# Where an attention kernel makes its modulation rows and loads its first rows

## What was changed

The row products, and the VectorE work that turns them into `mrow`, move from set-up to the attention block: on TensorE between the first pair's transposes and its first projection, on VectorE behind the first `split`. `wmod` arrives in two parts, and only its first 512 columns and the first batch's rows are loaded ahead of set-up's end; the rest of `wmod` follows the first batch, and the second batch's rows and the `gate` weights are loaded in the attention block. `wmod` and two helper tiles now lie in the space of the buffers `A`. The second batch's moments go ahead of `k_sum` and `sum_k`. In the loop, batch 0 takes four tiles of moments a turn and batch 1 three, so that the last turn has the root chain without moments.

```diff
+    A_all = sb("A", [P, 2, 4, 4, P])
+    A = [A_all[:, n, :, :, :] for n in range(2)]
+    flat = A_all[:, :, :, :, :].rearrange("p n a h l -> p (n a h l)")
+    wmod = flat[:, 0:EC * 6 * E].rearrange("p (c m) -> p c m", c=EC)
+    sT = LG[:, NT - 1, 0:EC * B].rearrange("p (c b) -> p c b", c=EC)
...
             @block.sync
             def _(sp):
                 sp.dma_start(cT[:, :, :], c_d).then_inc(small_in, 16)
-                sp.dma_start(wmod[:, :, :], wmod_d).then_inc(small_in, 16)
-                sp.dma_start(gate[:, :, :], gate_d).then_inc(small_in, 16)
-                for n in range(2):
-                    sp.dma_start(X1[:, n * TB:(n + 1) * TB, :], x_t[:, n * TB:(n + 1) * TB, :]).then_inc(x_in[n], 16)
-                sp.wait_ge(small_in, 48)
+                sp.dma_start(wmod[:, :, 0:4 * P], wmod_d[:, :, 0:4 * P]).then_inc(small_in, 16)
+                sp.dma_start(X1[:, 0:TB, :], x_t[:, 0:TB, :]).then_inc(x_in[0], 16)
+                sp.dma_start(wmod[:, :, 4 * P:6 * E], wmod_d[:, :, 4 * P:6 * E]).then_inc(wmod_in, 16)
+                sp.wait_ge(small_in, 32)
...
-                for n in range(3):
-                    for c in range(EC):
-                        mm = pe.matmul(pm[0:B, n, :], sT[:, c, :], wmod[:, c, 512 * n:512 * n + 512],
-                                       start=c == 0, stop=c == EC - 1)
-                mm.then_inc(mod_done, 1)
...
-                dve.wait_ge(mod_done, 1)
-                mp = pm[0:B, :, :].rearrange("b n f -> b (n f)").rearrange("b (k e) -> b k e", k=6)
-                dve.tensor_copy(mrow[:, SB, :], mp[:, 3, :]).then_inc(mod_ready, 1)
...
+            sp.dma_start(X1[:, TB:2 * TB, :], x_t[:, TB:2 * TB, :]).then_inc(x_in[1], 16)
+            sp.dma_start(gate[:, :, :], gate_d).then_inc(gate_in, 16)
+            sp.wait_ge(mod_ready, 3)
             sp.dma_start(mod_d, mrow[:, :, :]).then_inc(mod_out, 16)
             for n in range(2, 4):
                 sp.dma_start(X1[:, n * TB:(n + 1) * TB, :], x_t[:, n * TB:(n + 1) * TB, :]).then_inc(x_in[n], 16)
...
+            def modulation_rows():
+                pe.wait_ge(wmod_in, 16)
+                for n in range(3):
+                    for c in range(EC):
+                        mm = pe.matmul(pS4[0:B, n, :], sT[:, c, :], wmod[:, c, 512 * n:512 * n + 512],
+                                       start=c == 0, stop=c == EC - 1)
+                mm.then_inc(mod_done, 1)
+
             def first_pair():
                 x_transpose(0, 0)
+                modulation_rows()
                 qk(0, 0, 0, "q_done", ("h32_done", 1))
                 qk(0, 0, E, "k_done", ("q_parts", 1))
                 v(0, 0)
 
             first_pair()
+            pe.wait_ge(gate_in, 16)
             batches(pe, body)
...
                     if isinstance(b, int) and b < 2:
 
-                        lo = (2 + 3 * b) * TB
-                        for n in range((lo + 3 * i) // TB, (lo + 3 * i + 2) // TB + 1):
-                            dve.wait_ge(x_in[n], 16)
-                        moments(dve, range(lo + 3 * i, lo + 3 * i + 3))
+                        first_tile, per = ((2 * TB, 4), (5 * TB + 4, 3))[b]
+                        last_tile = (5 * TB + 4, NT)[b]
+                        lo, hi = first_tile + per * i, min(first_tile + per * (i + 1), last_tile)
+                        if lo < hi:
+                            for n in range(lo // TB, (hi - 1) // TB + 1):
+                                dve.wait_ge(x_in[n], 16)
+                            moments(dve, range(lo, hi))
                         if i == TB - 1:
-                            first_norm(dve, lo, lo + 3 * TB + 4 * b, (2 + b) * NEWTON_OPS)
+                            first_norm(dve, first_tile, last_tile + 4 * b, (2 + b) * NEWTON_OPS)
+
+            def modulation_rows():
+                dve.wait_ge(mod_done, 1)
+                mp = pS4[0:B, 0:3, :].rearrange("b n f -> b (n f)").rearrange("b (k e) -> b k e", k=6)
+                dve.tensor_copy(mrow[:, SB, :], mp[:, 3, :]).then_inc(mod_ready, 1)
...
             split(0, 0)
+            modulation_rows()
             q_sum(0, 0, None)
+            dve.wait_ge(x_in[1], 16)
+            moments(dve, range(TB, 2 * TB))
             k_sum(0, 0, None)
             sum_k(0, 0)
-            dve.wait_ge(x_in[1], 16)
-            moments(dve, range(TB, 2 * TB))
             first_norm(dve, TB, 2 * TB, NEWTON_OPS)
             batches(dve, body)
```

More of the change, by code:

```diff
@@ L195, in attention @@
     v_pad = [sb(f"v_pad{n}", [P, 2, HP, 3, D]) for n in range(2)]
+    A_all = sb("A", [P, 2, 4, 4, P])
[3 more added lines that the diff above has]
+    sT = LG[:, NT - 1, 0:EC * B].rearrange("p (c b) -> p c b", c=EC)
+    sgn, mag = (flat[0:B, (6 + n) * 2 * E:(7 + n) * 2 * E].rearrange("b (k e) -> b k e", k=2) for n in range(2))
+    wmod_in, mod_done, ga_parts = sem("wmod_in"), sem("mod_done"), sem("ga_parts")
     with ExitStack() as tmp:
@@ L202, in attention @@
         wq_raw = tb("wq_raw", [P, EC, 3 * E])
-        wmod, cT, sT = tb("wmod", [P, EC, 6 * E]), tb("cT", [P, EC, B]), tb("sT", [P, EC, B])
-        sgn, mag = tb("sgn", [B, 2, E]), tb("mag", [B, 2, E])
-        pm = tmp.enter_context(nc.psum_tensor("pm", [P, 3, 512], F32))
+        cT = tb("cT", [P, EC, B])
         pT = tmp.enter_context(nc.psum_tensor("pT", [P, 4, B], F32))
@@ L211, in attention @@
         small_in, wq_in = once("small_in"), once("wq_in")
-        silu_done, mod_done, modT_done = once("silu_done"), once("mod_done"), once("modT_done")
-        ga_parts = once("ga_parts")
+        silu_done, modT_done = once("silu_done"), once("modT_done")
         filled, masked, hi_done, lo_done = once("filled"), once("masked"), once("hi_done"), once("lo_done")
@@ L229, in _ @@
                 act.dma_start(wo_raw[:, :, :], wo_d).then_inc(wq_in, 16)
-                act.wait_ge(small_in, 48)
+                act.wait_ge(small_in, 32)
                 act.activation(sT[:, :, :], cT[:, :, :], ACT.Silu).then_inc(silu_done, 1)
@@ L236, in _ @@
             def _(pe):
-                pe.wait_ge(small_in, 48)
+                pe.wait_ge(small_in, 32)
                 pe.wait_ge(silu_done, 1)
@@ L315, in attention @@
     krow = [sb(f"krow{n}", [P, 2, E]) for n in range(2)]
-    A = [sb(f"A{n}", [P, 4, 4, P]) for n in range(2)]
     S = sb("S", [P, EC, P])
@@ L349, in attention @@
     sc_in = sem("sc_in")
+    gate_in = sem("gate_in")
     cleared = sem("cleared")
@@ new lines, in modulation_rows @@
+            def modulation_rows():
+                dve.wait_ge(mod_done, 1)
+                mp = pS4[0:B, 0:3, :].rearrange("b n f -> b (n f)").rearrange("b (k e) -> b k e", k=6)
+                dve.tensor_copy(mrow[:, SB, :], mp[:, 3, :]).then_inc(mod_ready, 1)
+                dve.tensor_scalar(mrow[:, CB, :], mp[:, 4, :], 1.0, None, ALU.add).then_inc(mod_ready, 1)
+                dve.tensor_scalar(sgn[:, :, :], mp[:, 2:6:3, :], 0.0, 2.0, ALU.is_ge, ALU.mult).then_inc(ga_parts, 1)
+                dve.wait_ge(ga_parts, 1)
+                dve.scalar_tensor_tensor(mag[:, :, :], sgn[:, :, :], -1.0, mp[:, 2:6:3, :], ALU.add, ALU.mult).then_inc(ga_parts, 1)
+                dve.wait_ge(ga_parts, 2)
+                dve.tensor_scalar(mag[:, :, :], mag[:, :, :], 0.25, None, ALU.max).then_inc(ga_parts, 1)
+                dve.wait_ge(ga_parts, 3)
+                dve.scalar_tensor_tensor(mrow[:, GA:GB + 1, :], sgn[:, :, :], -1.0, mag[:, :, :], ALU.add, ALU.mult).then_inc(mod_ready, 1)
```

## What the kernel has to compute

```python
mod = (silu(c) @ wmod).reshape(8, 6, 1, 256)          # c: 8x256, wmod: 256x1536
sa, ca, ga, sb, cb, gb = (mod[:, k] for k in range(6))
ga, gb = (sign(g) * maximum(abs(g), 0.25) for g in (ga, gb))   # sign(0) = 1
h = layernorm(x) * (1 + ca) + sa
x = x + ga * linear_attention(h, W_qkv, W_out)
h = layernorm(x) * (1 + cb) + sb
x = x + gb * moe(h)                                   # shared expert + top-1 of 32
```

## Where the time went without the edit

| what | value |
| --- | --- |
| median of 3 runs | 1450.98 us (1450.01 to 1450.99) |
| profiled execution | 1449.86 us, span 1448.3 us |
| TensorE busy, whole span | 1310.5 us (90%) |
| 0 to 20 us: TensorE, VectorE, ScalarE busy | 8.99, 7.35, 2.87 us |
| 20 to 40 us: the same, granted clock | 10.37, 6.58, 7.18 us, 0.61 |
| 40 to 55 us: the same, granted clock | 8.73, 8.69, 7.96 us, 0.84 |
| 75 to 110 us: the same, granted clock | 33.38, 26.12, 26.66 us, 1.00 |
| 110 to 145 us: the same, granted clock | 27.90, 26.46, 19.56 us, 0.90 |
| loads of set-up | `wmod` 1536 KB, `wq_raw` 768 KB, `wo_raw` 256 KB, `X` 1024 KB per batch, `gate` 32 KB |

### One profiled run, no edit

The page is one execution under the profiler, slowest core; times in us unless marked ns, Lnnn a source line. Parts: engine busy times, 40 slices in busy tenths (PEclk is TensorE's granted clock), DMA queues, the critical chain, the costliest instruction groups (busy, mean ns, idle before and its releaser), DMA issues. The chain is left out here.

```text
span 1448.3 us, 31682 instructions
## 1 busy us (share of the span) xinstructions
PE 1310.5 (90%) x10043; PEld 1106.8 (76%) x10044; DVE 702.2 (48%) x1504; ACT 721.1 (50%) x1290; POOL 721.6 (50%) x570
## 2 busy tenths in 40 slices
PE   4798989999999999959799699999999999969997
PEld 2686878888888887848587588888888877858886
DVE  3577776666676666645365422222122212216666
ACT  2575767777777777654355233333333333313332
POOL 1222635363636353551468486657565854225664
PEclk8899999999999999969999899999999999989999
DMA  6700110211102020052354553555453544223443
GB/s 212 248 2 2 33 64 24 73 36 58 64 30 90 4 94 0 29 138 73 106 166 160 202 167 132 179 172 179 151 174 130 188 137 167 73 88 104 146 144 116
DMA packets 97055, 157.69 MB, mean 109 GB/s; under 512 B 7512, under 2 KB 75096, under 8 KB 96864
## 3 DMA queue, kind: packets, MB, share of 16 engines
q1 hardware_dynamic: 61584, 98.91, 20.6%
q0 software_dynamic: 11008, 33.57, 7.2%
q10 hardware_dynamic: 24400, 24.39, 5.3%
HBM read 103.85 MB, written 52.99 MB: 108 GB/s over the span
## 5 line engine op out<-in xcount | busy, mean ns | idle before, releaser
L1849 POOL TENSOR_TENSOR w_hi<-raw,nought 128x1024 fp32r<-128x1024 f32 x62 | 117.3, 1892 | 153.4 <-DMA raw<-in_rw 142.4
L711 POOL TENSOR_SCALAR_AFFINE_SELECT A<-A 128x1536 f32<-128x1536 f32 x64 | 102.7, 1604 | 146.8 <-ACT A L643 146.7
L1989 DVE TENSOR_TENSOR r_prod<-r_U,r_act_g 128x512 f32<-128x512 f32 x84 | 58.1, 692 | 233.9 <-ACT r_act_g L1947 233.9
L1904 PE MATMUL r_D<-w_down,LG 128*128 x672 | 159.1, 380 | 1.5 <-ACT LG L1961 1.5
L1947 ACT ACTIVATE r_act_g<-r_G 128x512 f32<-128x512 f32 x84 | 50.2, 597 | 213.6 <-PE r_U L91 213.6
L1851 POOL TENSOR_TENSOR w_lo<-raw,w_hi 128x1024 fp32r<-128x1024 f32 x62 | 147.5, 2379 | 4.9
L1904 PEld LDWEIGHTS r_D<-w_down,LG 128*128 128x128 f32 x672 | 121.1, 190 | 15.1 <-issue 2.1
L1284 POOL DMA_INDIRECT slot_rows<-f_sw_raw,slot_i x64 | 69.1, 1080 | 67.9 <-DVE slot_i L1397 35.2
L691 POOL TENSOR_TENSOR qz<-qT,k_sums 128x512 f32<-128x512 f32 x33 | 43.2, 1310 | 106.4 <-DVE k_sums L772 106.4
L1983 DVE TENSOR_TENSOR x_lo<-r_X,x_hi 128x256 fp32r<-128x256 f32 x84 | 35.6, 425 | 121.9 <-ACT x_hi L1938 121.9
L643 ACT ACTIVATE A<-pS 128x1536 f32<-128x1536 f32 x64 | 92.2, 1440 | 0.0
(11 more groups left out here) (277 smaller groups left out, 3843.9 us busy)
## 6 DMA issues: line engine op xcount, KB each, us to landing
raw<-in_rw SPq DMA_DIRECT2D x64, 512.0 KB, 5.4
w_down<-in_rw SPq DMA_DIRECT2D x32, 512.0 KB, 3.8
slot_rows<-X SPq DMA_DIRECT2D x24, 512.0 KB, 6.3
r_rows<-slot_rows ACTq DMA_DIRECT2D x44, 256.0 KB, 2.9
slot_results<-LG ACTq DMA_DIRECT2D x42, 256.0 KB, 2.9
X<-in_x SPq DMA_DIRECT2D x8, 1024.0 KB, 12.2
f_sw_raw<-h_rows POOLq DMA_DIRECT2D x16, 512.0 KB, 4.5
out<-s_res SPq DMA_DIRECT2D x16, 512.0 KB, 3.2
```

What stands on the lines that cost most here:

```text
L711: pool.affine_select(out=a, in_=a, compare_op=ALU.is_ge, fill=0.0, base=0, pattern=[[0, 12], [1, P]], channel_multiplier=-1).then_inc(s["s ...
L1849: pool.tensor_tensor(w_hi[:, slot, w], raw[k][:, w], nought[:, :].broadcast_to([P, W3]), ALU.add).then_inc(w_lead, 1)
L1904: mm = pe.matmul(pD[:, 0:E], aT[k % 2][:, j, :], w_down[:, bass.ds(slot, 1), j * E:(j + 1) * E].rearrange("p a w -> p (a w)"), start=j == ...
```

## A guess before measuring

TensorE was taken to bound the attention loop, with loads and VectorE steps chained at its start. 5.5 us from the start plus 1.5 between the batches gave 7 us less: 1444 us, range 1439.5 to 1449.5.

## Timing with the edit

About level: a run takes 0.21% less time than it did.

The changed kernel took 1448.59 us (median of 15 runs, 1446.52 to 1451.36), the kernel before 1451.66 us beside it (1449.54 to 1454.65). The ratio is 0.9979, 95% interval 0.9971 to 0.9987: 3.1 us faster, where 7 were forecast. The range of 1439.5 to 1449.5 holds the time.

A forecast was written before the change was run, and what follows sets the result against it.

The forecast's parts named there:

- 5.5 from the start: Start of the attention block: shorter set-up, first projections at the higher clock and an earlier first mask save 5.5 us.
- 1.5 from the turns of batches 0 and 1: Between the batches: chain starts 1.4 us earlier, twice; four tiles a turn give part back; 1.5 us gained.
- Set-up would end near 17: End of set-up: near 17 instead of 24.6 us, some 7.6 us earlier.
- The rows would land 3 us sooner: Set-up's loads: the first batch's rows land behind 1,056 KB less, about 3 us sooner than 13.5.
- The twelve row products: Between first transposes and first projection: run from 19.3 to 27, leaving the projection about 2.6 of 7.6 us.
- The first three projections: Start of attention: TensorE, kept busy just before, runs them at its higher clock, saving some 1.3 us each.
- The first mask: Start of the attention loop: with the second moments moved ahead, it starts about 39 to 40, 45.7 before.
- The product of the attention gates: Attention block: rows ready near 30, product near 45 instead of 41.2, just in time.
- The strongest way to slower: Start: row products at lower clock, 10.3 us; gates' product at 48 or beyond; ends at 1453 us; slower 0.06.
- The root chain between the batches: Where TensorE idled 5.2 us: starts 1.4 us earlier without moments, twice; counted as 1.5 us after four-tile turns' cost.

## Afterwards

### Why the prediction was wrong

The forecast was 7 us: 5.5 from the start (a shorter set-up and a first pair of tiles at the higher clock) and 1.5 from the turns of batches 0 and 1. Measured were 3.1 us. The start brought more than forecast, and the turns, which were to gain, lost.

**The main cause.** Behind the new start, the new turns of VectorE cost most of what the start had won. With the new start and the old turns (three tiles of moments in each turn, the root chain behind the last) the kernel took 1443.79 us, 7.9 less than the kernel before; with the new turns on top (four tiles a turn in batch 0, none in the last turns) 1448.99 on the same chip. That is a loss of 5.2 us for a step that was forecast to bring 1.5. With set-up made longer, so that the attention block started 3 to 4 us later, the same pair took 1447.45 and 1451.61: 4.2 us again. On the old start, however, the new turns cost nothing that can be measured (1452.01 against 1451.72 us), so it is the two together that cost it.

**How the turns cost it.** VectorE masks the scores of each tile, and in even turns (turns and batches are counted from 0) TensorE waits for that mask. Each fourth tile of moments delays the mask by 0.4 us: in turn 6 of batch 0 TensorE waits 0.93 instead of 0.54 us. Three such turns are 1.2 us. The larger part is the clock: behind this wait of 0.93 us TensorE fell to its lower clock, and the product of A and v took 1.84 us instead of 1.08, with the operations next to it 1.6 us in all. In batch 1 it fell again behind a wait of 1.01 us, for 1.2 us more, and stayed low for longer behind the wait between the batches, which cost 0.6 us. The root chain gave 0.6 back. That is 1.2 + 1.6 + 1.2 + 0.6 - 0.6 = 4.0 us in one profiled execution, and by the start of the masks its lead over the kernel before shrank from 5.5 to 1.5 us in these turns; in a second execution it shrank from 6.7 to 2.5. In all three profiled executions with the new start and the new turns, turn 4 or turn 6 of batch 0 and turn 2 of batch 1 fell; in the two with the new start and the old turns neither did. Turn 2 of batch 0 is no part of this: there the clock fell in the kernel before too, behind a wait of 0.96 us.

TensorE was also kept busy in the same waits by repeated products, with VectorE's turns unchanged. The granted clock from 110 to 145 us, around the first turns of batch 1, was then 1.00 instead of 0.80, and the kernel 6.1 us ahead of the kernel before at the first mask of batch 1, instead of 3.3 to 4.5; in turn 1 of batch 2 it was 8.0 us ahead, instead of 1.8 to 2.8. Some 2.7 us of that were won behind the wait between the batches, where the kernel before is at the lower clock too, and so aren't the change's. The median fell by 2.0 us, with overlapping intervals. So the profiled executions show that the falls of the clock cost time in these turns; how large their part of the 5.2 us is can only be read from single executions.

The Trainium skill, on the page "TensorE: Matmul & The Clock Gate", section "A second HAM failure mode: psum-queue depth-cycling", tells of a kernel in which frequent short idles of TensorE between groups of products make its clock swing between its two levels. The traces here agree for the changed kernel: its waits were 0.93 to 1.35 us in a turn of about 8 us, and some of them were followed by the lower level.

**What the steps of the prediction came to.**

- Set-up would end near 17: it ended at 16.8. The rows would land 3 us sooner: 2.9. Right.
- The twelve row products would run from 19.3 to 27, and the first projection start near 27: 19.3 to 26.1, and 26.0. The start is right; the end was 0.9 too late by the forecast's own 6.8 us for the products. The first products took 0.86 us and the later ones 0.43, as they had in set-up.
- The first three projections would run at the higher clock and save some 1.3 us each: their twelve products start 0.12 us apart, 0.21 before, so each takes about 1.2 us less. Right.
- The first mask would come at 39 to 40: 38.6. The start's 5.5 us were too few: the new start with the old turns measured 7.9 us, by the interval of its ratio 6.4 to 10.5. Its profiled execution was 6.6 us ahead at the first mask, 5.5 in the next turn, 4.3 at the last mask of attention and 4.9 at its end. So the 5.5 is what the loop shows, and where the medians have the rest isn't shown.
- The product of the attention gates would come near 45, just in time: 44.6, and the output weights held up nothing. The strongest way to slower had all twelve products at the lower clock and this product late; neither happened.
- The root chain between the batches would start 1.4 us earlier, twice, without moments in its turn, and four tiles a turn would give part of that back; this was counted as a gain of 1.5 us. This is the step that failed: it came out as a loss of 5.2 us. The chain did start earlier, but gained only 0.6 and 0.2 us, since three of its operations took over 1 us at the end of batch 0 where two had before, and one at the end of batch 1 where none had. And the price of four tiles was taken as less than the chain's gain, with nothing in the sum for TensorE's clock behind its longer waits.

That the time still lay in the forecast range is luck: 2.4 us more from the start than forecast made up for some of the 6.7 us by which the turns missed.

**What stays open.** The same turns on the old start had a wait of 0.94 us in turn 6 that was not followed by the lower clock. Nor is it settled why the wait of 1.0 us in turn 2 of batch 1, which is the same in every kernel but the one whose TensorE was kept busy, was followed by it only with the new start and the new turns. That a fall came at two different starts of the attention block speaks against a mere coincidence, but it came in another turn there, and what decides wasn't found. And of the 5.2 us, the profiled executions show 1.6 to 2.6 by the end of attention and 2.9 to 3.3 by their whole times; the rest isn't in these executions, and single executions differ by some us behind attention.

### What to carry to other kernels

Moving work from set-up into the loop's shadow pays if the chain behind set-up is what starts the loop; the time that the moved work takes on the busiest engine comes off the gain, and here that engine's clock gave some back. Before a side job is made heavier to shorten one turn, look in the trace at the waits of TensorE in the turns that will carry it: a wait that grows from half a microsecond to one may cost more by the clock behind it than by its length (here 0.4 us by its length and 1.6 by the clock, where the clock fell). Two changes that are measured together can hide that one of them loses: here one of them alone was 8 us faster.

### What the runs showed of the hardware

- Waits of TensorE of 0.93 to 0.94 us in turns 4 and 6 of batch 0 were followed by its lower clock in three of eight cases; waits of 0.54 to 0.55 us in the same turns in none of six. Waits of 0.96 to 1.36 us in turn 2 of batch 0 were followed by it in seven of seven, and waits of 1.00 to 1.02 us in turn 2 of batch 1 in three of seven. So the length of the wait alone doesn't decide.
- Single operations of VectorE on 24 or 28 numbers a partition, 0.18 us as a rule, took 1.03 to 1.43 us in the unrolled root chain, at the end of batch 0 two of them with the old turns and three with the new, at the same places in every execution of the same chain. Why isn't shown by the trace.
- At the end of the loop over the routed experts TensorE idled 1.8 us in seven of eight profiled executions and 4.9 us in the eighth, without a wait that the profile shows.
